# A bridge between two stages of a block: a third folded matrix ahead of the second group on ScalarE, the first rope step ahead of the third statistics, and a group's shifts in one product

**Trace summary.** The page is one execution under the profiler, slowest core; times in us unless marked ns, Lnnn a source line. Parts: engine busy times, 40 slices in busy tenths (PEclk is TensorE's granted clock), DMA queues, the critical chain, the costliest instruction groups (busy, mean ns, idle before and its releaser), DMA issues. The chain is left out here.

```text
span 1094.8 us, 23168 instructions
## 1 busy us (share of the span) xinstructions
PE 915.2 (84%) x8521; PEld 681.6 (62%) x8521; DVE 813.4 (74%) x1760; ACT 636.8 (58%) x1455; POOL 493.0 (45%) x666
## 2 busy tenths in 40 slices
PE   3026999999569999999999999999994599999930
PEld 1024888888357755666666566566473499998820
DVE  3895565555579879999999999999268655565647
ACT  1662444443367727888888888888848344444400
POOL 2625777775346622223233232323310377777620
PEclk9557999999779999999999999999997699999965
DMA  8823565554638673545555465553269333333258
GB/s 300 301 92 112 187 237 198 217 199 158 216 91 290 209 230 75 119 105 130 126 128 127 121 128 109 113 119 78 61 189 324 120 107 102 102 103 103 95 196 298
DMA packets 101550, 172.81 MB, mean 158 GB/s; under 512 B 17664, under 2 KB 65408, under 8 KB 101440
## 3 DMA queue, kind: packets, MB, share of 16 engines
q1 hardware_dynamic: 87808, 134.09, 42.1%
q0 software_dynamic: 13632, 37.24, 10.5%
HBM read 101.55 MB, written 69.47 MB: 156 GB/s over the span
## 5 line engine op out<-in xcount | busy, mean ns | idle before, releaser
L1972 ACT ACTIVATE spare<-h_psS 128x512 f32<-128x512 f32 x576 | 308.6, 598 | 55.2 <-PE h_psS L1857 47.0
L2000 DVE TENSOR_REDUCE h_part<-h_psM 128x2 f32<-128x1024 f32 (+3 forms) x256 | 252.3, 1019 | 13.2 <-PE h_psM L1832 5.8
L2031 POOL TENSOR_SCALAR_AFFINE_SELECT spare<-spare 128x256 f32<-128x256 f32 x256 | 99.9, 409 | 267.4 <-ACT spare L1972 267.4
L903 PE MATMUL m_psG<-wgu,m_x_hi 128*128 x568 | 191.7, 419 | 1.7 <-DVE m_x_lo L976 1.0
L1857 PE MATMUL h_psS<-h_QT,h_KT 49*128 49x512 f32 x720 | 177.8, 387 | 0.7 <-DMA h_QT<-h_row 0.6
L1888 PE MATMUL h_psO<-spare,a_VP 128*17 128x256 f32 (+3 forms) x3072 | 167.7, 329 | 0.5 <-POOL spare L2031 0.4
L863 POOL DMA_INDIRECT ys<-m_y,m_slot_u x142 | 140.5, 989 | 57.2 <-issue 35.0
L1832 PE MATMUL h_psM<-h_KT,h_QT 48*128 48x128 f32 (+1 forms) x720 | 157.1, 384 | 0.1
L857 POOL DMA_INDIRECT m_xg<-xn,m_slot_u x138 | 133.8, 969 | 47.3 <-issue 35.3
L965 ACT ACTIVATE m_act_g<-m_psG 128x256 f32<-128x256 f32 x142 | 54.8, 386 | 140.3 <-PE m_psG L903 140.3
L1857 PEld LDWEIGHTS h_psS<-h_QT,h_KT 49*128 49x128 f32 x720 | 92.0, 186 | 49.8 <-ACT spare L1972 27.4
(11 more groups left out here) (256 smaller groups left out, 1501.2 us busy)
## 6 DMA issues: line engine op xcount, KB each, us to landing
xn<-spare SPq DMA_DIRECT2D x16, 512.0 KB, 4.4
wg_d<-wgu SPq DMA_DIRECT2D x16, 512.0 KB
results<-ys SPq DMA_DIRECT2D x16, 512.0 KB, 5.8
a_KD<-spare SPq DMA_DIRECT2D x32, 256.0 KB, 3.1
a_OD<-spare SPq DMA_DIRECT2D x128, 64.0 KB, 2.4
wgu<-wg_d SPq DMA_DIRECT2D x16, 512.0 KB, 10.3
last<-ys SPq DMA_DIRECT2D x16, 512.0 KB, 7.8
h_KT<-a_KD SPq DMA_DIRECT2D x60, 132.0 KB
```

The source lines that it names most:

```text
L903: m = pe.matmul(out, s[:, c, :], ww[c], start=(n == 0), stop=(n == 3 * CC - 1))
L1972: act.activation(prob[k % NP][:, h, :], psS[x % NS][:, :], ACT.Exp).then_inc(s_read, 1)
L2000: m = dve.tensor_reduce(out, psM[k % NM][:, :, at:at + n], AX.X, ALU.max, negate=True)
L2031: m = pool.affine_select(block, block, [[0, 2], [1, P]], ALU.is_ge, 0.0, 0, -1)
```

**Old kernel.**

| what | value |
|---|---|
| median of 3 runs | 1097.34 us (1095.27 to 1097.38) |
| the profiled execution | 1096.47 us, its span 1094.8 us |
| PE, DVE, ACT, POOL busy over the span | 84%, 74%, 58%, 45% |
| 300 to 310 us: PE, DVE, ACT, POOL busy | 8.44, 3.95, 6.21, 4.36 us |
| 310 to 320 us: PE, DVE, ACT, POOL busy | 1.95, 9.68, 6.30, 2.83 us |
| 340 to 350 us: PE, DVE, ACT, POOL busy | 8.93, 9.66, 7.87, 7.42 us |

**Computes.**

```python
x = x + 0.5 * ffn(layernorm(x))       # 8 experts, the best 2 of each token, weighted
x = x + attention(layernorm(x))       # the part that the change touches opens this line
x = x + 0.5 * ffn(layernorm(x))

# attention, in short (H = 16 heads, latent width L = 64)
q_lat, k_lat, v_lat = x @ Wq_down, x @ Wk_down, x @ Wv_down
q = concat(q_lat @ Wq_up_c, rope(q_lat @ Wq_up_e))
k = concat(k_lat @ Wk_up_c, rope(k_lat @ Wk_up_e))
y = softmax(causal(q k^T / 4)) (v_lat @ Wv_up) @ Wc
```

**Patch.** Group 2 is now combined like groups 0 and 1, by VectorE alone (`ALONE = 3`), so `first(2)` and `add(2)` are gone, and GpSimd's first addition is that of group 3. ScalarE makes the high part of the third folded matrix (`high_fold(2)`) ahead of `deviate(1)` and `normal(1)`, copies `wc` early, and the listed order of its steps for groups 0 to 2 differs. VectorE takes the third low fold ahead of `invert(1)`, and the first rope step (`turn_e("ke", 0)`) ahead of `measure(2)`; `invert(2)` comes behind `low(1)`. The four products of a group's shifts, one for each tile of 128 tokens, are one product over four columns.

```diff
--- before.py
+++ after.py
@@ -1231,6 +1231,7 @@
         packed, p_read, chi_done, summed, ehi_done, elo_done, v_made, v_out = (
             sem(n) for n in ("packed", "p_read", "chi_done", "summed", "ehi_done", "elo_done", "v_made", "v_out"))
         UNREAD = 10
+        ALONE = 3
         FOLDS = [(w, c) for w in (1, 0, 2) for c in range(CC)]
         READS = {"ke": 2, "kc": 3, "qe": 5, "qc": 6}
 
@@ -1370,8 +1371,8 @@
             def _(act):
                 def first(g):
                     act.wait_ge(y_in[g % NF], 32 * (g // NF + 1))
-                    if g >= 4:
-                        act.wait_ge(xs_done, g - 3)
+                    if g >= ALONE + 2:
+                        act.wait_ge(xs_done, g - ALONE - 1)
                     for a in range(PER):
                         t = PER * g + a
                         act.activation(part0[g % 2][:, a, :], yg[0][g % NF][:, a, :], ACT.Copy, scale=weight[:, 0, t:t + 1]
@@ -1437,6 +1438,7 @@
                 act.wait_ge(g_made, 1)
                 act.activation(w_c[:, :, C:C + M], psT[0][:, 0:CC * M].rearrange("p (c e) -> p c e", e=M), ACT.Copy
                                ).then_inc(ghi_done, 1)
+                act.activation(w_c[:, :, 0:C], wc[:, :, :], ACT.Copy)
                 copy_heads(0)
                 copy_heads(1)
                 deviate(0)
@@ -1445,24 +1447,30 @@
                 high_fold(1)
                 high(0)
                 copy_heads(2)
+                high_fold(2)
                 deviate(1)
                 normal(1)
-                first(2)
-                high_fold(2)
+                high_c("kc", 0)
                 first(3)
+                high(1)
+                act.wait_ge(ones, len(VP))
+                value_out(0, 0)
+                value_out(0, 1)
                 deviate(2)
-                act.activation(w_c[:, :, 0:C], wc[:, :, :], ACT.Copy)
-                act.wait_ge(ones, len(VP))
+                high_c("qc", 0)
+                normal(2)
+                high_e("ke", 0)
                 for g in range(NG):
-                    high_c("kc", g)
-                    if g + 1 < NG:
-                        high(g + 1)
-                    if g + 2 < NG:
-                        normal(g + 2)
-                    high_e("ke", g)
-                    value_out(g, 0)
-                    value_out(g, 1)
-                    high_c("qc", g)
+                    if g > 0:
+                        high_c("kc", g)
+                        if g + 1 < NG:
+                            high(g + 1)
+                        if g + 2 < NG:
+                            normal(g + 2)
+                        high_e("ke", g)
+                        value_out(g, 0)
+                        value_out(g, 1)
+                        high_c("qc", g)
                     high_e("qe", g)
                     if g + 4 < NG:
                         first(g + 4)
@@ -1474,16 +1482,16 @@
             @block.vector
             def _(dve):
                 def combine(g):
-                    if g < 2:
+                    if g < ALONE:
                         dve.wait_ge(y_in[g], 32)
                         for t in range(PER * g, PER * g + PER):
                             dve.scalar_tensor_tensor(X[:, t, :], yg[0][g][:, t % PER, :], weight[:, 0, t:t + 1], X[:, t, :],
                                                      ALU.mult, ALU.add).then_inc(x_half, 1)
                     else:
-                        dve.wait_ge(xs_done, g - 1)
+                        dve.wait_ge(xs_done, g - ALONE + 1)
                     for a in range(PER):
                         t = PER * g + a
-                        if g < 2:
+                        if g < ALONE:
                             dve.wait_ge(x_half, t + 1)
                         dve.scalar_tensor_tensor(X[:, t, :], yg[1][g % NF][:, a, :], weight[:, 1, t:t + 1], X[:, t, :],
                                                  ALU.mult, ALU.add).then_inc(x_done, 1)
@@ -1504,9 +1512,8 @@
                         dve.wait_ge(xn_done, PER * (g - 1))
                     dve.reciprocal(rstd[j][:, :], std[:, g, :]).then_inc(rs_done, 1)
                     dve.wait_ge(rs_done, 2 * g + 1)
-                    for a in range(PER):
-                        m = dve.tensor_scalar(shift[j][:, a:a + 1], mv[j][:, a, 0:1], rstd[j][:, a:a + 1], -1.0, ALU.mult, ALU.mult)
-                    m.then_inc(rs_done, 1)
+                    dve.scalar_tensor_tensor(shift[j][:, :], mv[j][:, :, 0], -1.0, rstd[j][:, :], ALU.mult, ALU.mult
+                                             ).then_inc(rs_done, 1)
 
                 def low(g):
                     for c in range(CC):
@@ -1552,19 +1559,24 @@
                     low_fold(n)
                 low(0)
                 measure(1)
-                invert(1)
                 for n in range(2 * CC, 3 * CC):
                     low_fold(n)
+                invert(1)
                 combine(2)
-                measure(2)
                 dve.wait_ge(rope_in, 16)
                 for g in range(NG):
                     turn_e("ke", g)
-                    if g + 2 < NG:
-                        invert(g + 2)
-                    low_c("kc", g)
-                    if g + 1 < NG:
-                        low(g + 1)
+                    if g == 0:
+                        measure(2)
+                        low_c("kc", 0)
+                        low(1)
+                        invert(2)
+                    else:
+                        if g + 2 < NG:
+                            invert(g + 2)
+                        low_c("kc", g)
+                        if g + 1 < NG:
+                            low(g + 1)
                     turn_e("qe", g)
                     low_c("qc", g)
                     if g + 3 < NG:
@@ -1574,7 +1586,7 @@
             @block.gpsimd
             def _(pool):
                 def add(g):
-                    pool.wait_ge(part_done, PER * (g - 1))
+                    pool.wait_ge(part_done, PER * (g - ALONE + 1))
                     rows = X[:, PER * g:PER * g + PER, :]
                     pool.tensor_tensor(rows, rows, part0[g % 2][:, :, :], ALU.add).then_inc(xs_done, 1)
 
@@ -1616,8 +1628,7 @@
                     top = made.low[rows, 1, 0:Q]
                     pool.affine_select(top, top, [[0, Q]], ALU.not_equal, 1.0, 0, 1).then_inc(mask_made, 1)
                 pool.wait_ge(mask_made, 12)
-                pool.wait_ge(x_done, 2 * PER)
-                add(2)
+                pool.wait_ge(x_done, ALONE * PER)
                 add(3)
                 for g in range(NG):
                     rotate("ke", g)
```

**Forecast.** The prediction took VectorE's queue to set the pace where the change acts, standing only at the opening. It summed 6.5 + 2 - 1.5 = 7 us saved, giving 1090.3 us, range 1086.8 to 1094.8.

**Effect.** The kernel needs nearly the same time, 0.47% less.

| what | before | after |
|---|---|---|
| median of 12 runs each | 1096.48 us | 1091.8 us |
| after to before | | 0.9953, 95% interval 0.9931 to 0.9975 |
| profiled execution, its span | 1096.47 us, 1094.8 us | 1095.02 us, 1093.1 us |
| start of the bridge in the span | 284.96 us | 287.18 us |
| length of the bridge | 110.87 us | 106.93 us |

A forecast was written before the change was run, and what follows sets the result against it.

The forecast's parts named there:

- The opening: Start of the bridge, VectorE's stops up to combining group 2: 4.01 + 1.54 + 0.46 + (3.79 - 1.67) - 1.67 = 6.5 us saved.
- The shifts: Each group's four shift products (0.58 us) made one (0.18 us): up to 0.4 us a group, 2 us over eight groups.
- The loss in the first groups: ScalarE reaches group 3's deviation late, behind the first rotated key's high part, and VectorE waits: 1.5 us off, an estimate.
- What the bridge saves reaches the end: Behind the bridge: the heads start behind its last group, so its saving, 7 us, should reach the end.
- The strongest way to no gain: ScalarE-GpSimd loop, not VectorE, sets the groups; 6.5 us returned, about 1098 us; chances: within 0.2% 0.09, slower 0.03.

**Why the prediction was right, and which of its terms were off.**

The prediction was 1090.3 us, from 7 us saved; measured was 1091.8 us, from a ratio of 0.9953, which is 5.1 us with an interval of 2.7 to 7.6 us. The main cause of the gain is in the opening of the bridge, the stage that the change touches: VectorE, whose queue sets the pace there, no longer stops, above all because it combines group 2 by itself and waits for no addition by GpSimd. With that part alone the kernel took 0.9963 of the time before (0.9945 to 0.9981). In the traces the combination of group 3 starts 7.70 us sooner, counted from the start of the bridge, and 3.94 us of that are left at its end. The forecast of 7 us is thus 3 us more than the profiled bridge gave: the time fell into the stated range because the range was wide and the opening right, while the term for the shifts had the wrong sign in the bridge of this kernel.

- **The opening, 6.5 us: right.** It was the sum of the wait for the fold (4.01 us), the wait for GpSimd's addition (1.54 us), 0.46 us at the reciprocal and 2.1 us of slowed combination, less 1.67 us for the half that VectorE takes over. All of these waits are gone in the trace after. With the four shift products put back in the changed kernel the lead at the combination of group 3 was 7.20 us, and 7.70 us with the one product. Which part carries it was tested: with group 2 given to VectorE alone the bridge was 2.9 us shorter. With the fold moved alone nothing was gained (1.0013, 0.9996 to 1.0030): the wait for the addition grew from 1.54 to 6.31 us.

- **The shifts, 2 us saved over eight groups: the step that failed.** The prediction priced the one product at 0.18 us, like the reciprocal, and it is 0.16 us where GpSimd is at rest. But in the last group it took 1.29 us and ended with a GpSimd addition that had begun 0.01 us earlier, and in the five groups before that it took 0.21 to 0.42 us, each time ending with a GpSimd instruction. The four products it replaces took 0.58 us beside the same addition. They read one tensor each and a column of scalars; the one product reads two tensors from SBUF. The Trainium skill, in "SBUF — State Buffer", section "Who interferes with whom", says that a VectorE instruction with two SBUF inputs contends with a GpSimd instruction that reads SBUF, for a pair of ports that is an exclusive lock, and that one with at most one SBUF input, outside VectorE's 2-port modes, does not; the 1.29 us and the 0.58 us agree with both. That the number of inputs is what decides rests on these durations and on the page; no run changed it alone.

  Through the normalisation the delay reached TensorE, which stood 2.03 us instead of 1.29 us, and whose granted clock then was 0.50 for about 3 us. Together the lead fell by 2.2 us: 0.7 us for the late product and 1.5 us for the clock, since in a kernel whose product was as late but whose clock stayed at 1.00 only 0.7 us were lost there. With the four products put back in the changed kernel the bridge was 1.3 us shorter, so there the one product saved 0.9 us up to group 5 and then lost 2.2 us.

  The sign hangs on the rest of the order: with the high part of group 0's rotated key one step earlier on ScalarE, the clock was kept and the one product made the bridge 2.35 us shorter than the four did (102.10 against 104.45 us). In the whole time no gain by it is shown. Put alone into the kernel before, the time was 1.0042 of before (1.0013 to 1.0072), for a cause that was not split further. The changed kernel took 0.9953 of before with it and 0.9986 (0.9959 to 1.0012) with the four, against the order of the bridges, and with the key's step moved it was 0.9943 and 0.9947.

- **The loss in the first groups, 1.5 us taken off: the size was too small and the way another.** The prediction had ScalarE late with the high part of the first rotated key, then with the deviation of group 3, and VectorE waiting for that deviation. VectorE did not wait there. The late high part acted another way: GpSimd's subtraction and addition of group 0 ran beside VectorE's combination of group 3, which took 3.70 us instead of 2.15 us. Group 1 then lost 1.0 us more in waits for TensorE and ScalarE, and 1.0 us was won back over the groups 2 to 5. With that high part one step earlier on ScalarE the combination took 2.38 us and the bridge 102.10 us, 4.8 us less than after the change. Of these 3.3 us were there by group 5, and 1.5 us came from TensorE's clock, which was kept in the last group.

- **What the bridge saves reaches the end: right in the pair of traces, less sure over runs.** The span behind the bridge was 698.97 us before and 698.99 us after. But it was 4 us longer in two of the experiments, where the granted clock was 0.50 for some 10 us. Their bridges of 105.64 us and 102.10 us went with medians of 1094.87 us and 1091.5 us. The lost 4 us may be part of the reason; each was seen in one launch of ten, so that is not shown. So end-to-end differences of some 2 us between variants of this kernel say little about the bridge, and the bridge's own length in the trace was the finer measure. It rests on one profile for each kernel, and is good to about 0.5 us.

- **The strongest way to no gain: not seen.** It was that the loop through ScalarE and GpSimd sets the groups and returns the whole 6.5 us. The groups ran at 10.7 us instead of 11.0 us, and the lead grew from 5.2 to 6.2 us over groups 2 to 5.

**What to carry to other kernels.**

Waits that stand one behind the other in one engine's rows may have run side by side; taking one away lengthens the next unless what that one hangs on is moved too, so ask for each wait when its releaser could be done at the earliest. Before several small instructions are made one, count their tensor inputs: one that reads two tensors from SBUF can be held for as long as GpSimd's instruction lasts, whatever its own length (1.29 us instead of 0.16 us here). And when an opening is shortened, look at which instructions of VectorE and GpSimd now meet.

**What the runs showed of the hardware.**

- A VectorE product of 4 columns, read from two tensors and 0.16 us by itself, took 1.27 to 1.29 us in four places in three profiles, each time starting 0.01 to 0.02 us behind a GpSimd addition of 1.26 to 1.29 us and ending with it. Four products of one column each, on one tensor and a column of scalars, took 0.58 us beside the same addition.
- TensorE's granted clock fell to 0.50 after a stand of 2.03 us in the changed kernel and not after an equal stand of 2.03 us in the kernel with the key's step moved; after stands of 1.29 to 1.36 us it was kept.
- Some 20 us behind the bridge the clock fell to 0.50 for about 10 us in two of seven profiles, with TensorE busy 3.7 of 4 us ahead of it, and stayed at 1.00 in others with the same instructions in the same order and 3.7 us busy too. It costs about 4 us. What sets it was not found.
